# Small inputs among the constants, and written-out orders for the first round and the last blocks

### What is the reference?

```python
x = layernorm(patchify(img)) * ln1_w @ W.T          # embedding
x = layernorm(x) * ln2_w + pos
x = x + out0(mixed_attention(layernorm(x)))          # 16 heads, mixed with reattn_w, normed over heads
x = x + tree(layernorm(x))                           # 8 trees of 255 nodes, 7 decisions per tree
x = x + out1(attention(layernorm(x)))
x = x + sum(top2(gate) * expert_e(x)) + shared(x)    # 16 experts of width 352
```

### What does the change do?

The twelve small inputs and `g_ln1` become columns of the one array `const` (478 columns of 4 bytes on 128 partitions; `toward` packed as bf16), and their DMAs and waits go. The mask `att_sums` gets a semaphore of its own, waited for at step N0 of block 0 and not at qk0. All engines but SyncE get a written list of steps for the first round and one for the last rounds; the string runs only for rounds 1 to 6 between them. Idle products are taken from block 6 and block 7 in part, and some waits for free banks are made to fit the new orders.

```diff
-SETUP = SPLIT + 10
+SETUP = SPLIT + 9
-                   ("pos", NT * D), ("minushalf", L), ("start", 1), ("third", 1), ("token", 2 * NT)])
+                   ("pos", NT * D), ("minushalf", L), ("start", 1), ("third", 1), ("token", 2 * NT),
+                   ("wx", H), ("b_tree", FC), ("b_sh1", SC), ("b_in1", 6), ("g_head", H), ("b_out0", DC), ("b_out1", DC),
+                   ("b_sh3", SC), ("b_sh2", DC), ("g_ln1", KP), ("b_gate", E_), ("g_ln2", D), ("toward", NODES // 2)])
...
-        b_gate = sb("b_gate", [TT, E_])
-        g_ln1 = sb("g_ln1", [128, KP])
+        b_gate = C("b_gate", TT)
+        g_ln1 = C("g_ln1")
...
+        PE_OPENING = """embed0.0 embed1.0 turne.0 xA.0 qk0.0 qk1.0 qk2.0 qk3.0 qk4.0 qk5.0 qk6.0 qk7.0 S0.0 T0.0 S1.0 T1.0 S2.0 M0.0 Va0.0 T2.0
+            Vb0.0 M1.0 S3.0 M2.0 T3.0 W0.0 Va1.0 M3.0 Vb1.0 W1.0 Va2.0 Vb2.0 embed0.1 W2.0 Va3.0 embed1.1 Vb3.0 turne.1 W3.0 outP0.0
...
+        PE_CLOSING = """z11.6 z12.6 y10.6 M3.7 y11.6 z13.6 y12.6 z14.6 y13.6 W1.7 y14.6 z15.6 y15.6 leafP0.6 leafP1.6 leafT.6 Va2.7 Vb2.7 W2.7
+            leafX.6 q1a.6 q1b.6 Va3.7 Vb3.7 s1_0.6 s1_1.6 q1c.6 r1_0.6 s1_2.6 r1_1.6 s1_3.6 r1_2.6 W3.7 r1_3.6 o1P.6 o1T.6 outP0.7
+            outP1.7 o1X.6 outT.7 sh0.6 up0.6 sh1.6 lg.6 sh2.6 up1.6 sh3.6 up2.6 sh4.6 up3.6 sh5.6 up4.6 outX.7 up5.6 shP0.6 shP1.6
+            z0.7 z1.7 z2.7 y0.7 y1.7 z3.7 y2.7 shT.6 y3.7 z4.7 z5.7 z6.7 y4.7 z7.7 y5.7 z8.7 y6.7 z9.7 y7.7 z10.7 y8.7 y9.7 z11.7
...
-        def rounds(eng, order, steps):
+        def rounds(eng, order, steps, opening="", closing=""):
...
-            for r in range(-ahead, NB + behind):
+            listed_steps(opening)
+            for r in range(1, NB - 1) if opening else range(-ahead, NB + behind):
                 for s, k in plan:
                     if 0 <= r + k < NB:
                         steps(s, r + k)
+            listed_steps(closing)
...
-            act.dma_start(g_ln1[:, :], dram["g_ln1"]).then_inc(gain_in, 16)
             act.dma_start(b32, dram["b_e"]).then_inc(b_in, 16)
-            for dst, src in small:
-                act.dma_start(dst, src).then_inc(small_in, 16)
...
-            chains = {"xA": (0, 0, 18), "leafX": (NB - 1, NB - 1, 11), "s1_0": (NB - 1, NB - 1, 9), "r1_1": (NB - 2, NB - 1, 4),
-                      "r1_2": (NB - 2, NB - 1, 8), "o1X": (NB - 2, NB - 1, 11)}
+            chains = {"xA": (0, 0, 18), "leafX": (NB - 1, NB - 1, 9), "s1_0": (NB - 1, NB - 1, 3), "r1_1": (NB - 1, NB - 1, 4),
+                      "r1_2": (NB - 2, NB - 1, 4), "r1_3": (NB - 2, NB - 1, 4), "o1X": (NB - 1, NB - 1, 9)}
...
-                    freed(mix_copied, r - 1, 2 * PAIRS - 2 + 2 * m)
+                    freed(mix_copied, r - 1, 2 * PAIRS if r == 1 else 2 * PAIRS - 2 + 2 * m)
...
-                            pe.wait_ge(qkv_in, 32)
+                            pe.wait_ge(qkv_in, 16)
...
-                dve.wait_ge(small_in, 16 * len(small))
```

More of the change, by code:

```diff
@@ L90, with constants @@
                    ("head4", 4), ("right", 2), ("below", TT), ("below16", E_), ("iota", E_),
-                   ("pos", NT * D), ("minushalf", L), ("start", 1), ("third", 1), ("token", 2 * NT)])
-def constants():
+                   ("pos", NT * D), ("minushalf", L), ("start", 1), ("third", 1), ("token", 2 * NT),
+                   ("wx", H), ("b_tree", FC), ("b_sh1", SC), ("b_in1", 6), ("g_head", H), ("b_out0", DC), ("b_out1", DC),
+                   ("b_sh3", SC), ("b_sh2", DC), ("g_ln1", KP), ("b_gate", E_), ("g_ln2", D), ("toward", NODES // 2)])
+def constants(given):
     c = np.zeros((128, CW), np.float32)
@@ L129, in constants @@
     put("right", rights)
+    for name, a in given.items():
+        put(name, a)
+    put("toward", (toward.view(np.uint32) >> 16).astype(np.uint16).view(np.float32))
     w = np.float32(1) / np.float32(10000.0) ** (np.arange(D // 4, dtype=np.float32) / np.float32(D // 4 - 1))
@@ L136, in constants @@
     empty.view(np.int32)[:, 0] = T + np.arange(SLOT_ROWS) % 128
-    return c, toward, empty
+    return c, empty
 def program(nc, dram, out_dram):
@@ L270, in phase1 @@
         w_gate = sb("w_gate", [128, DC, E_])
-        b_gate = sb("b_gate", [TT, E_])
-        g_ln1 = sb("g_ln1", [128, KP])
[L273 to L276, removed]
+        b_gate = C("b_gate", TT)
+        g_ln1 = C("g_ln1")
+        g_ln2 = C("g_ln2", TT)
+        g_head = C("g_head", VR)
+        b_out0 = C("b_out0")
+        b_tree = C("b_tree")
         b_tree2 = sb("b_tree2", [128, FC])
-        b_in1 = sb("b_in1", [128, 6])
+        b_in1 = C("b_in1")
         b_k1 = sb("b_k1", [128, DC, 4])
         b_q1 = sb("b_q1", [128, DC])
-        b_out1 = sb("b_out1", [128, DC])
-        b_sh1 = sb("b_sh1", [128, SC])
+        b_out1 = C("b_out1")
+        b_sh1 = C("b_sh1")
         b_sh12 = sb("b_sh12", [128, SC])
[L284 to L287, removed]
+        b_sh3 = C("b_sh3")
+        b_sh2 = C("b_sh2")
+        toward = C("toward").bitcast(BF16)
+        wx = C("wx")
         wm = sb("wm", [128, 2])
@@ L312, in phase1 @@
         zb = sb("zb", [128, 2, TB])
-        toward32 = th[:, :, :].rearrange("p a t -> p (a t)")[:, 0:NODES]
         dec = sb("dec", [128, TB], BF16)
@@ L354, in phase1 @@
         parts_out = semaphore("parts_out")
-        small_in = semaphore("small_in")
-        gain_in = semaphore("gain_in")
+        sums_in = semaphore("sums_in")
         cleared = semaphore("cleared")
@@ L453, in phase1 @@
         first = [(const[:, :], dram["const"]), (w_tok[:, :, :], dram["w_tok"])]
[L454 to L460, removed]
         rest = [
@@ L484, in phase1 @@
         SP_ORDER = """load> prefetch< prefetch_more< sh0< prefetch_rest< slots< shN<"""
+        PE_OPENING = """embed0.0 embed1.0 turne.0 xA.0 qk0.0 qk1.0 qk2.0 qk3.0 qk4.0 qk5.0 qk6.0 qk7.0 S0.0 T0.0 S1.0 T1.0 S2.0 M0.0 Va0.0 T2.0
+            Vb0.0 M1.0 S3.0 M2.0 T3.0 W0.0 Va1.0 M3.0 Vb1.0 W1.0 Va2.0 Vb2.0 embed0.1 W2.0 Va3.0 embed1.1 Vb3.0 turne.1 W3.0 outP0.0
+            outP1.0 xA.1 outT.0 qk0.1 qk1.1 qk2.1 qk3.1 qk4.1 qk5.1 qk6.1 qk7.1 S0.1 T0.1 S1.1 S2.1 T1.1 M0.1 T2.1 outX.0 M1.1 z0.0
+            z1.0 z2.0 y0.0 Va0.1 y1.0 z3.0 Vb0.1 y2.0 z4.0 y3.0 z5.0 S3.1 z6.0 y4.0 z7.0 T3.1 M2.1 y5.0 W0.1 y6.0 z8.0 Va1.1 y7.0
+            Vb1.1 z9.0 y8.0 z10.0 y9.0"""
@@ new lines, in phase1 @@
+        PE_CLOSING = """z11.6 z12.6 y10.6 M3.7 y11.6 z13.6 y12.6 z14.6 y13.6 W1.7 y14.6 z15.6 y15.6 leafP0.6 leafP1.6 leafT.6 Va2.7 Vb2.7 W2.7
+            leafX.6 q1a.6 q1b.6 Va3.7 Vb3.7 s1_0.6 s1_1.6 q1c.6 r1_0.6 s1_2.6 r1_1.6 s1_3.6 r1_2.6 W3.7 r1_3.6 o1P.6 o1T.6 outP0.7
+            outP1.7 o1X.6 outT.7 sh0.6 up0.6 sh1.6 lg.6 sh2.6 up1.6 sh3.6 up2.6 sh4.6 up3.6 sh5.6 up4.6 outX.7 up5.6 shP0.6 shP1.6
+            z0.7 z1.7 z2.7 y0.7 y1.7 z3.7 y2.7 shT.6 y3.7 z4.7 z5.7 z6.7 y4.7 z7.7 y5.7 z8.7 y6.7 z9.7 y7.7 z10.7 y8.7 y9.7 z11.7
+            y10.7 z12.7 y11.7 z13.7 y12.7 z14.7 y13.7 y14.7 z15.7 y15.7 leafP0.7 leafP1.7 leafT.7 leafX.7 q1a.7 q1b.7 rk.6 s1_0.7
+            s1_1.7 q1c.7 r1_0.7 s1_2.7 s1_3.7 r1_1.7 r1_2.7 r1_3.7 o1P.7 o1T.7 o1X.7 lg.7 sh0.7 rk.7 sh1.7 up0.7 sh2.7 count.7 sh3.7
+            up1.7 up2.7 place.7 sh4.7 up3.7 up4.7 sh5.7 up5.7 list.7 shP0.7 shP1.7 shT.7"""
@@ new lines, in phase1 @@
+        ACT_OPENING = """embed0.0 embed1.0 xA.0 qk0.0 qk1.0 qk2.0 qk3.0 qk4.0 qk5.0 qk6.0 qk7.0 S0.0 S1.0 T0.0 S2.0 M0.0 T1.0 M1.0 T2.0 S3.0 M2.0
+            T3.0 W0.0 W1.0 M3.0 embed0.1"""
+        ACT_CLOSING = """W2.6 embed1.7 leafX.5 q1a.5 W3.6 q1b.5 outP0.6 s1_0.5 outP1.6 q1c.5 xA.7 s1_1.5 qk0.7 qk1.7 s1_2.5 qk2.7 s1_3.5 qk3.7
+            qk4.7 o1P.5 qk5.7 qk6.7 qk7.7 S0.7 o1X.5 S1.7 T0.7 sh0.5 lg.5 S2.7 sh1.5 sh2.5 sh3.5 sh4.5 T1.7 M0.7 sh5.5 outX.6 z0.6
+            M1.7 shP0.5 z1.6 z2.6 z3.6 z4.6 T2.7 z5.6 S3.7 z6.6 shP1.5 W0.7 z7.6 T3.7 z8.6 z9.6 z10.6 M2.7 z11.6 z12.6 z13.6 z14.6
+            z15.6 M3.7 leafP0.6 W1.7 leafP1.6 leafX.6 W2.7 q1a.6 q1b.6 s1_0.6 s1_1.6 q1c.6 s1_2.6 s1_3.6 o1P.6 W3.7 outP0.7 outP1.7
+            o1X.6 sh0.6 sh1.6 sh2.6 sh3.6 sh4.6 sh5.6 shP0.6 outX.7 shP1.6 z0.7 z1.7 z2.7 z3.7 z4.7 z5.7 z6.7 z7.7 z8.7 lg.6 z9.7
+            z10.7 z11.7 z12.7 z13.7 z14.7 z15.7 leafP0.7 leafP1.7 leafX.7 q1a.7 q1b.7 s1_0.7 s1_1.7 q1c.7 s1_2.7 s1_3.7 o1P.7 o1X.7
+            lg.7 sh0.7 sh1.7 sh2.7 sh3.7 sh4.7 sh5.7 shP0.7 shP1.7"""
@@ new lines, in phase1 @@
+        DVE_OPENING = """patch.0 ln2.0 ln3.0 ln4.0 T0.0 U0.0 qk0.0 T1.0 R0.0 U1.0 Va0.0 T2.0 Vb0.0 U2.0 R1.0 N0.0 T3.0 U3.0 Va1.0 R2.0 N1.0 Vb1.0
+            Va2.0 R3.0 N2.0 Vb2.0 patch.1 Va3.0 N3.0 Vb3.0 ln2.1 ln3.1 ln4.1 outN.0 T0.1 outM.0 U0.1 T1.1 qk0.1 U1.1"""
+        DVE_CLOSING = """R0.7 up5.5 z0.6 y0.6 T2.7 Va0.7 y1.6 z2.6 y2.6 Vb0.7 z4.6 y3.6 y4.6 U2.7 N0.7 R1.7 y5.6 shN.5 z6.6 T3.7 y6.6 y7.6 U3.7
+            z8.6 y8.6 N1.7 z10.6 y9.6 Va1.7 y10.6 y11.6 z12.6 y12.6 Vb1.7 y13.6 z14.6 y14.6 R2.7 y15.6 R3.7 N2.7 leafN.6 Va2.7 Vb2.7
+            leafM.6 Va3.7 Vb3.7 N3.7 s1_0.6 s1_1.6 r1_0.6 r1_1.6 s1_2.6 p1_0.6 r1_2.6 s1_3.6 p1_1.6 r1_3.6 p1_2.6 p1_3.6 o1N.6 o1M.6
```

(71 more changed lines are left out.)

### What does the profiler show before the change?

How to read it: one execution, slowest core, us unless ns; L and a number is a source line. 1 busy time by engine, 2 the same in 40 slices (tenths; PEclk the granted TensorE clock), 3 DMA queues, 4 the chain that set the end, 5 groups by cost and what they waited for, 6 DMA issues and landing times. The chain is left out here.

```text
span 1542.0 us, 28323 instructions
## 1 busy us (share of the span) xinstructions
PE 1416.3 (92%) x10917; PEld 1006.2 (65%) x10917; DVE 734.9 (48%) x2010; ACT 574.6 (37%) x1221; POOL 431.5 (28%) x300
## 2 busy tenths in 40 slices
PE   3289889999999999999999999999889889999996
PEld 2266657766776777677667767766666656666664
DVE  3115365566566556656656565665444441222221
ACT  0033352455246245524634452463233223333332
POOL 0006042023303412340332234033100124554543
PEclk7689989999999999999999999999999999999998
DMA  8301010001001000100100010000008223333332
GB/s 288 136 1 47 1 47 1 2 9 55 1 10 55 1 2 9 55 1 10 33 23 1 9 55 1 10 9 1 2 9 326 89 86 49 54 50 56 49 56 31
DMA packets 31630, 66.63 MB, mean 43 GB/s; under 512 B 13031, under 2 KB 24439, under 8 KB 28124
## 3 DMA queue, kind: packets, MB, share of 16 engines
q1 hardware_dynamic: 18374, 51.09, 9.9%
q0 software_dynamic: 11328, 13.42, 5.5%
q10 hardware_dynamic: 1798, 0.32, 0.1%
HBM read 53.30 MB, written 12.11 MB: 42 GB/s over the span
## 5 line engine op out<-in xcount | busy, mean ns | idle before, releaser
L622 ACT ACTIVATE we<-bank 128x288 f32<-128x288 f32 (+3 forms) x352 | 165.5, 513 | 250.0 <-PE bank L862 91.0
L596 POOL TENSOR_TENSOR var<-var,const 100x36 f32<-100x36 f32 x32 | 202.1, 6314 | 60.0 <-DVE we L1243 58.6
L784 PE MATMUL bank<-xTB,we 128*128 128x288 f32 x704 | 199.8, 420 | 11.8 <-DVE big L1292 7.3
L784 PEld LDWEIGHTS bank<-xTB,we 128*128 128x128 f32 x704 | 128.4, 194 | 61.8 <-issue 20.2
L1570 PE MATMUL bank<-we,big 128*128 x408 | 148.0, 485 | 0.0
L862 PE MATMUL bank<-we 128*128 128x288 f32 x512 | 134.1, 414 | 1.7 <-ACT we L622 1.7
L784 PE MATMUL bank<-big,we 128*128 128x288 f32 x512 | 125.5, 406 | 0.0
L874 PE MATMUL bank<-we 128*101 128x512 f32 x256 | 120.7, 601 | 0.3
L784 PE MATMUL bank<-we 128*128 128x288 f32 x448 | 115.1, 413 | 4.5 <-DVE load L1096 3.9
L1272 DVE SCALAR_TENSOR_TENSOR big<-bank,const,zb 128x288 f32<-128x288 f32 x128 | 66.2, 518 | 102.0 <-PE bank L818 98.9
L1532 POOL DMA_INDIRECT out<-w_out,slot x51 | 81.0, 1587 | 119.6 <-ACT w_out L1648 109.7
(11 more groups left out here) (175 smaller groups left out, 2182.6 us busy)
## 6 DMA issues: line engine op xcount, KB each, us to landing
we<-in_we SPq DMA_DIRECT2D x1, 11968.0 KB, 33.0
we<-in_patches_t SPq DMA_DIRECT2D x8, 864.0 KB, 5.4
we<-in_patches SPq DMA_DIRECT2D x8, 864.0 KB, 8.1
we<-in_we SPq DMA_DIRECT2D x1, 3264.0 KB, 13.3
we<-in_w_qkv SPq DMA_DIRECT2D x1, 3072.0 KB
token_x<-xg SPq DMA_DIRECT2D x8, 288.0 KB, 2.9
out<-big SPq DMA_DIRECT2D x8, 288.0 KB, 2.9
we<-in_we SPq DMA_DIRECT2D x1, 2176.0 KB, 12.5
```

The costliest lines, as they stand in the source:

```text
L596: nc.gpsimd.tensor_tensor(var[:, 2, :], var[:, 1, :], minus[0:SP2, 0:L], ALU.pow).then_inc(mix_rstd.sem, 1)
L622: nc.scalar.activation(dst, src, ACT.Identity, **kw).then_inc(sem.sem, 1)
L784: last = nc.tensor.matmul(dst, weight[0:n, k, cols], x[0:n, k, :], start=k == 0, stop=k == chunks - 1)
```

### How long did it take before?

| | |
|---|---|
| time, median of 3 runs | 1542.39 us (1540.63 to 1543.84) |
| the profiled execution's own time, and its span | 1543.84 us, 1542.0 us |
| TensorE busy | 1416.3 us, 92% |
| VectorE / ScalarE / GpSimd busy | 48% / 37% / 28% |
| TensorE busy in 30 to 40, 60 to 80 us | 0.00, 0.00 us |
| granted clock, mean over the span | 0.966 |

### What did the forecast say?

TensorE bounds the kernel, busy 92% of the span, with its largest holes at the opening. Terms: 43 (opening waits) + 4 (orders) + 7 (closing) = 54 us, or 1488 us, range 1477 to 1498.

### What happened to the run time?

The kernel now needs 3.6% less time.

| | before | after |
|---|---|---|
| time, median of 4 runs each | 1541.51 us (1533.42 to 1543.84) | 1484.9 us (1482.99 to 1486.99) |
| the profiled execution's own time, and its span | 1543.84, 1542.0 us | 1484.16, 1482.4 us |
| TensorE busy | 1416.3 us, 92% | 1399.0 us, 94% |
| granted clock, mean over the span | 0.966 | 0.983 |

The ratio is 0.964, with a 95% interval of 0.9617 to 0.9663; the time fell by 56.6 us.

The account below looks back on a forecast made before the run.

Parts of the forecast that it names:

- Two waits in series, 43 us: Opening: waits for ScalarE's issuing and VectorE's setup both go, second turn at about 37.4 instead of 80.67, 43 us off.
- The two norms: Opening, between the first turn and the second turn: from 70.94 to 80.67, taken as 9.7 us.
- The second turn: Opening, TensorE turning the normed block after the two norms: about 37.4 us instead of 80.67.
- The longer constant array, 0.8 us: Opening: block 0's embedding ends about 0.8 us later than 24.8, an estimate from a third more bytes.
- The turn: Opening, after the embedding's end and an eviction of about 0.5 us, ahead of the two norms: 1.52 us.
- Opening order, 4 us: Blocks 0 and 1: written orders gain 4 us; TensorE was idle 6.4 of 40 us in 160 to 200 us.
- Block 6's idle products, 6.7 us: Closing: block 6 loses 15 of its 23 idle products, 6.7 us; block 7's W3 and outP fill its waits.
- Block 7's ten idle products, 4.5 us less a part: Closing: block 7 loses ten idle products, 4.5 us, part of what is dropped turning into plain waiting.
- The closing: Blocks 6 and 7: idle products dropped, part turning into plain waiting, taken as 7 us together; expert stage keeps its length.
- The feared other side: Both ends: listed steps ahead of their input, each hole growing by over 20 us, 1548 us; chance of slower 1%.

### Why was the prediction right, and where a term was not?

The main cause of the measured outcome: the thirteen small DMAs held up the opening twice in series, and laying their data into the one constant array took both holds away. The first qk product started at 37.2 us and not at 82.7, 45.6 of the 59.6 us by which the profiled spans differ. With the inputs moved alone (and the mask's wait put later) it started at 38.6 us and the time fell from 1539.6 to 1499.3 us; with the orders written out alone, idle products trimmed, it started at 82.5 us and the time fell to 1530.6 us.

- **Two waits in series, 43 us.** Forecast: ScalarE, busy issuing until 42 us, and then VectorE, waiting for the landing until 68 us, both leave the path. Held; measured 45.6 us. With the issuing put back and nobody waiting for the landing, the kernel took 1503.6 us and the first qk product came at 56.3 us: 19.1 us were the issuing (1.28 of them a table load of ScalarE that the forecast left out), 26.4 us the landing. The two norms, taken as 9.7 us, took 9.73 us. The second turn, forecast for 37.4 us, came at 35.6. The mask's wait, moved in the same change, was not tried alone; its load lies in the queue ahead of one that landed at 34.1 us, so it can hardly have held a product that started at 37.2.
- **The longer constant array, 0.8 us.** Not there: the array grew from 641 to 880 KB and took 4.8 us from issue to landing, against 4.9. The embedding ended at 24.43 us against 24.80; over the five profiled executions with the long array it ended between 24.4 and 26.4 us, over the two with the short one at 24.8 and 25.7, so the start scatters by more than the cost. The turn took 0.86 and not 1.52 us, since it came 0.5 us behind the embedding, at a granted clock of 1.00, and not 19.4 us behind it, at 0.50.
- **Opening order, 4 us.** The stretch from the first qk product to block 0's leaf products fell by 7.0 us, from 161.4 to 154.4. But with the inputs moved and the order left as it was it already fell to 157.0, and TensorE's idle time in it went only from 15.1 to 13.5 us. Five profiled executions with the written list gave 154.4 to 156.9 us, at mean clocks of 0.93 to 0.96, and the two with the old order 157.0 and 161.4, at 0.95 and 0.93. So the list's share of the 7 us is not pinned down. The reason given, filled holes, covers some 1.5 us, and not in the hole that was read for it: block 1's first attention steps leave TensorE idle 6.6 us in 40, against 6.4 before. The rest went with the granted clock, and whether the list moves the clock stays open; that the size comes near 4 us is luck in part.
- **Block 6's idle products, 6.7 us.** Held in the mechanism. From block 5's leaf products to block 7's the kernel lost 7.2 us, with idle time nearly the same (16.7 and 16.3 us) and busy time 6.8 us less: block 7's needed work took the place of matmuls that nobody reads. But 1.5 of the 7.2 us is ranking work of block 6 that the new order only moved behind block 7's leaf products, so the gain is about 5.7 us. Products worth 6.7 us and moved work of 1.5 us are gone from the stretch, and busy time fell by 6.8 us: some 1.4 us came back, in a stretch whose last part ran at a clock of 0.95 and not 0.97.
- **Block 7's ten idle products, 4.5 us less a part.** This term was mis-sized. The stretch up to the experts got 2.0 us longer, 1.5 us of it the ranking work moved in. Up to the turn of block 7's last norm it got 2.1 us shorter (61.2 to 59.1); with all ten put back it was 61.2 us again, the ranking work included, so the six products ahead of the second attention saved 2.1 us. The two behind the leaf products only became waiting. Behind the last norm the routing took 35.7 us in place of 31.5: the same matmuls were busy 31.5 us and not 28.3, at a clock of 0.81 and not 0.89, and waiting rose from 3.2 to 4.2 us. With the two products ahead of that norm's turn put back they were busy 28.0 us and the routing took 33.2 us. With all ten put back they were busy 29.8 us. So these two products, worth 0.9 us where they ran, kept the clock up and saved 1.7 to 3.5 us of busy time behind them. The rest is waiting under the new order; one part of it is the rank products, put ahead of a needed step, which now wait 0.6 us for VectorE's `gsum`.

The closing was put at 7 us and measured 5.1 (7.2 less 2.0, in which the moved ranking work cancels). The five middle rounds gave 1.9 us: in before one round took 137.5 us and not 135.9, at a mean clock of 0.99. Such a round turned up with the inputs moved alone (139.0 us) and with two products put back (137.5 us) too, in no fixed place, so it seems to belong to the execution and not to the change.

The forecast sum, 54 us and 1488 us, met 56.6 us and 1484.9 us. That it came so close is in part luck: between the profiled spans, 59.6 us apart, the opening gave 2.6 us more than forecast, the stretch behind it 3.0 and the middle rounds 1.9 more, the closing 1.9 less. The feared other side, a listed step ahead of its input, shows nowhere in the feared size of 20 us. It shows small: the rank products' 0.6 us, 1.6 with two idle products put back, and none before. Once the weights are there, the longest wait of TensorE in the kernel after is 3.9 us, and the kernel before has that one too (the first embedding product behind the scaling of the weights).

### What carries over to other kernels?

Small inputs are cheap in bytes and dear in place: here thirteen of them, 0.3 MB, cost 45 us, 19 because the engine that issued them had the first eviction to do, 26 because one operation waited for all of them to land. Look at what the first eviction's engine has in its queue, and give each wait only the data that it needs. When idle matmuls are trimmed, replace them with real work; where there is none, see for each place whether the next step waits anyway, because one that only fills a wait costs nothing and may keep the clock up: here two of them saved 1.5 to 2.5 us behind them, while six on the path cost 2.1 us. That gain is read from the profiled stretches; the medians, 2.0 us apart with ranges that overlap, do not resolve it. When two kernels are compared by stretch, cut at the same piece of work, and count the instructions on both sides: work that changed sides looks like a gain in one stretch and a loss in the next.

### What did the runs show of the hardware?

- An issuing queue stalls for long. ScalarE's issue of two DMAs of 1 KB each took 26.8 us together (5.34 to 32.15 us) while SyncE's large loads were in flight, and SyncE's own issue of `w_out` stood 21.8 us beside it. In the kernel after, which no longer has the small DMAs, SyncE's issue still stood 19.9 us. The Trainium skill, page "DMA: Bandwidth & Descriptors", section "Issuing engines are not separate DMA queues", says that DMAs of all issuing engines run on the same 16 engines and interleave; the two stalls beside each other fit that, but no run here separates it from other causes. It also says that the time to initiate a DMA is usually small relative to the DMA itself, and here the issuing was 19 us on the path, so the measurement decides. Its section "Rules for kernel authors" advises to coalesce many small transfers into one large one, as the change did; with the inputs moved alone the kernel was 40.3 us faster, which agrees.
- The granted clock of the same 1236 matmuls in the stretch behind the opening came out between 0.93 and 0.96 from one run to another, worth up to 2.5 us between runs with the same lists, and a round of steady work took 1.6 to 3.2 us longer in three of the profiled executions. Over 12 us behind gaps of 1.4 and 0.8 us with small matmuls between them it stood at 0.50, the level of 1.2 GHz. With the first gap at 0.5 us it was 0.72 and 0.58 over the same 12 us in two executions with the new order, and 0.72 in both with the old one. The Trainium skill, page "TensorE: Matmul & The Clock Gate", section "What's actually happening", describes a gate that follows how busy the engine has been lately; that the low stretch came behind sparse work in all the closings shown agrees. The lone slow rounds came in nearly full work: in the slow one of the kernel before, the clock was 0.91 over 715 to 735 us, with TensorE busy 18.8 of those 20 us.
